# Interleaving divisions and back transposes by 512 tokens in a one-core convolution, attention and expert block

**Profiler page.** How to read it: one execution, slowest core, us unless ns; L and a number is a source line. 1 busy time by engine, 2 the same in 40 slices (tenths; PEclk the granted TensorE clock), 3 DMA queues, 4 the chain that set the end, 5 groups by cost and what they waited for, 6 DMA issues and landing times.

```text
span 249.9 us, 5663 instructions
## 1 busy us (share of the span) xinstructions
PE 189.8 (76%) x1869; PEld 167.6 (67%) x1869; DVE 179.9 (72%) x536; ACT 109.3 (44%) x242; POOL 142.5 (57%) x142
## 2 busy tenths in 40 slices
PE   0497999999899979677856302209999999999582
PEld 0343988998799969664643301108999999997482
DVE  2879999869439656497877897526989988895052
ACT  2574054000600072135788630807777777775000
POOL 3079960199989940000477777700787777778160
PEclk9999999999999999999976555556999999999757
DMA  6900019430400000900011115537577867871392
GB/s 180 398 0 1 3 45 424 173 138 3 169 1 3 0 5 0 341 5 3 21 55 53 53 55 128 180 76 262 185 264 254 263 217 250 288 245 54 117 302 105
DMA packets 22011, 33.24 MB, mean 133 GB/s; under 512 B 3384, under 2 KB 14176, under 8 KB 21328
## 3 DMA queue, kind: packets, MB, share of 16 engines
q1 hardware_dynamic: 17456, 26.10, 30.8%
q0 software_dynamic: 2272, 4.69, 5.4%
q10 hardware_dynamic: 2256, 2.10, 2.6%
HBM read 16.91 MB, written 6.73 MB: 95 GB/s over the span
## 4 chain that ended last, share of the span: by engine, by line
PE 53%; DVE 20%; POOL 11%; issue 7%; DMA 6%; ACT 2%; SPq 0%; ACTq 0%; POOLq 0%; DVEq 0%
PE ps L1045 20%; PE ps L998 11%; POOL rank_rows L458 6%; PE ps L1251 5%; POOL expert_rows L453 5%; DVE ar_ln L727 3%; PE ps L1072 3%; PE ps L1287 2%; PE ps L1255 2%; DMA ar_qf<-rank_rows 2%; DVE ar_u L703 2%; DMA ar_ln<-in_x_tok 2%; PE ps L1219 2%; PE ps L1027 1%; PE ps L1015 1%
## 5 line engine op out<-in xcount | busy, mean ns | idle before, releaser
L322 POOL TENSOR_TENSOR ar_t<-bandf,pwt 128x640 f32<-128x640 f32 (+1 forms) x48 | 50.5, 1094 | 27.3 <-PE ps L1045 15.6
L458 POOL DMA_INDIRECT rank_rows<-ar_t x39 | 45.3, 1161 | 25.3 <-ACT ar_t L472 14.9
L1045 PE MATMUL ps<-ar_x,ar_t 128*128 128x128 f32 (+2 forms) x480 | 55.5, 274 | 1.9 <-DVE ar_x L709 1.7
L1045 PEld LDWEIGHTS ps<-ar_x,ar_t 128*128 128x128 f32 x480 | 54.6, 191 | 3.4 <-issue 3.4
L453 POOL DMA_INDIRECT expert_rows<-ar_t,rt x32 | 31.0, 968 | 40.8 <-DVE ar_t L894 31.6
L998 PE MATMUL ps<-ar_ln 128*128 128x128 f16 x468 | 34.0, 225 | 0.8 <-issue 0.5
L998 PEld LDWEIGHTS ps<-ar_ln 128*128 128x128 f16 x468 | 30.6, 101 | 2.1 <-DVE ar_ln L951 1.5
L959 DVE SCALAR_TENSOR_TENSOR ar_t<-ar_t 128x512 f16<-128x512 f32 x39 | 27.0, 693 | 1.3
L472 ACT ACTIVATE ar_t<-ps 128x512 f32<-128x512 f32 x39 | 23.3, 597 | 9.3 <-PE ps L998 9.0
L1251 PE MATMUL ps<-w2p,ar_t 128*128 x312 | 25.5, 220 | 0.0
L472 ACT ACTIVATE ar_kv<-ps 128x512 f32<-128x512 f32 x16 | 8.9, 598 | 33.5 <-PE ps L1060 22.8
(11 more groups left out here) (136 smaller groups left out, 333.9 us busy)
## 6 DMA issues: line engine op xcount, KB each, us to landing
ar_ln<-w1p SPq DMA_DIRECT2D x39, 256.0 KB, 3.2
ar_t<-expert_rows SPq DMA_DIRECT2D x39, 65.0 KB, 2.9
w1raw<-in_w SPq DMA_DIRECT2D x1, 2048.0 KB, 8.5
ar_qf<-in_w1r SPq DMA_DIRECT2D x2, 1024.0 KB, 6.1
ar_kv<-in_w SPq DMA_DIRECT2D x1, 2048.0 KB, 8.2
bandf<-in_band SPq DMA_DIRECT2D x3, 640.0 KB, 6.5
ar_ln<-in_x_tok SPq DMA_DIRECT2D x4, 256.0 KB, 4.1
ar_u<-in_x_ch ACTq DMA_DIRECT2D x1, 1024.0 KB, 4.9
```

The source lines that it names most:

```text
L322: ins = engine.tensor_tensor(out[:, o, g0:g1], band, w.unsqueeze(2).unsqueeze(3).broadcast_to(shape), ALU.mult)
L458: pool.indirect_dma_start(back_d, bass.IndirectOffsetOnAxis(ap=meta[t % UX][:, 1:2].bitcast(U32), axis=0), yy[u], None).then_inc(s_ysc[u], 16)
L1045: ins = mm_(out[:, :, y0:y1], th[h % 2][:, at:at + P], xpv[ty][:, :, g, y0 + dy:y1 + dy], start=dy == 2, stop=dy == 1)
```

**Old kernel.**

- time, median of 3 runs: 252.5 us (251.83 to 254.24)
- profiled execution: time, span: 251.7 us, 249.9 us
- TensorE matmul busy: 189.8 us (76%)
- VectorE busy: 179.9 us (72%)
- GpSimd busy: 142.5 us (57%)
- ScalarE busy: 109.3 us (44%)
- chain that ended last: PE, DVE, POOL, issue: 53%, 20%, 11%, 7%

**Task.**

```python
# convolution and linear attention, heads of 16
qkv = conv(ln(x), w_qkv)                                  # 1x1, 384 channels
agg = conv(conv(qkv, w_dw, groups=384), w_pw, groups=48)  # 5x5 per channel, then grouped 1x1
q, k, v = split(concat([qkv, agg]))                       # 16 heads
q, k = relu(q), relu(k);  v = concat([v, 1])
vk  = einsum('bhds,bhes->bhde', v, k)
out = einsum('bhde,bhes->bhds', vk, q)
out = out[:, :, :-1] / (out[:, :, -1:] + 1e-15)           # the divisions
x   = x + batchnorm(conv(out, w_proj))
# mixture of experts, 8 experts, 2 of them per token
t = tokens(x)
probs = softmax(ln(t) @ W_g);  top_w, top_idx = top_k(probs, 2)
t = t + sum_k top_w[k] * (gelu(ln(t) @ w1[e_k] + b1[e_k]) @ w2[e_k] + b2[e_k])
```

**Modification.** The four second back transposes of q1 are split: two, then the first division, one, the second division, the residual of chunk 0, and the last one. The third and fourth divisions move behind the work of chunks 0 and 1. All numerators use the first pair of PSUM banks, so each waits for the division before. Gates are computed ahead of positions. ScalarE and TensorE orders follow.

```diff
-        PAIR = [0, 3, 0, 0]
...
             o_copy(0, (0,))
-            for c in range(CH):
-                q1_out(c)
+            q1_out(0)
+            q1_out(1)
             o_copy(0, (1,))
-            o_copy(1)
+            q1_out(2)
+            o_copy(1, (0,))
+            q1_out(3)
+            o_copy(1, (1,))
...
-            def back2(ty):
+            def back2(ty, chunks=range(CH)):
...
-                for c in range(CH):
+                for c in chunks:
...
             back1(11)
-            back2(2)
+            back2(2, (0, 1))
...
-                acc = pairs[PAIR[c]][:].rearrange("p (g w) -> p g w", g=2)[:, :, 0:2 * NW].rearrange("p g (t c) -> p g t c", c=NW)
+                acc = pairs[0][:].rearrange("p (g w) -> p g w", g=2)[:, :, 0:2 * NW].rearrange("p g (t c) -> p g t c", c=NW)
...
             norm1(0)
+            back2(2, (2,))
             norm1(1)
-            norm1(2)
             residual(0)
+            back2(2, (3,))
             for c in range(CH):
                 statistics(c)
                 choose(c)
                 if c:
                     scales(c)
+                gates(c)
                 positions(c)
-                gates(c)
                 if c + 1 < CH:
                     residual(c + 1)
-                if c == 0:
-                    norm1(3)
+                if c < 2:
+                    norm1(c + 2)
...
-                elif c >= 2:
-                    pe.wait_ge(s_o, (1, 3)[c - 2])
+                else:
+                    pe.wait_ge(s_o, c)
...
             def tokens(c):
                 pe.wait_ge(s_x2, c + 1)
-                if c < 2:
-                    pe.wait_ge(s_o, 2)
-                else:
+                if c >= 2:
                     pe.wait_ge(s_row0, (c - 1) * CT)
...
             back_to_channels(0, (0,))
             numerators1(0)
+            back_to_channels(0, (1,))
             numerators1(1)
-            back_to_channels(0, (1,))
-            numerators1(2)
             project(0)
             back_to_channels(1)
             tokens(0)
             logits(0)
             project(1)
+            numerators1(2)
             for c in range(CH):
                 prefix(c)
+                if c + 1 < CH:
+                    tokens(c + 1)
+                    logits(c + 1)
                 if c == 0:
                     numerators1(3)
                 if c + 2 < CH:
                     back_to_channels(c + 2)
-                if c + 1 < CH:
-                    tokens(c + 1)
-                    logits(c + 1)
-                if c + 2 < CH:
                     project(c + 2)
```

More of the change, by code:

```diff
@@ L1093, in numerators1 @@
                     pe.wait_ge(s_b1, 12)
-                elif c >= 2:
-                    pe.wait_ge(s_o, (1, 3)[c - 2])
+                else:
+                    pe.wait_ge(s_o, c)
                 for i in range(CT):
                     t = c * CT + i
-                    ins = mm_(ps[2 * PAIR[c] + i // 2][:, i % 2 * NW:(i % 2 + 1) * NW], q1[:, t * P:(t + 1) * P], aev[1][:, t // 2], start=True, stop=True)
+                    ins = mm_(ps[i // 2][:, i % 2 * NW:(i % 2 + 1) * NW], q1[:, t * P:(t + 1) * P], aev[1][:, t // 2], start=True, stop=True)
                 ins.then_inc(s_num, 1)
```

**After the run.** Change in run time: +3.3%.

| | before | after |
|---|---|---|
| median | 252.23 us (10 runs, 250.81 to 256.1) | 260.77 us (10 runs, 259.0 to 262.5) |
| ratio, 95% interval | | 1.0331 (1.0282 to 1.0379) |
| profiled execution: time, span | 251.7, 249.9 us | 260.74, 258.9 us |
| VectorE busy | 179.9 us | 178.5 us |
| TensorE busy | 189.8 us | 196.0 us |

The change makes the kernel 8.5 us slower. VectorE does no more work than before; it waits more. From here on the chunks of 512 tokens are called chunk 1 to chunk 4. The timeline of the kernel after, all engines at the end of the changed stretch, answers the earlier trace rows.

A forecast was written before the change was run, and what follows sets the result against it. VectorE's serial work of the four chunks was taken as the bound, not the scatters. 3.1 us late at the third chunk plus 1.0 gave 4.1, of which 3.8 was kept: 256.3 us, range 253.4 to 258.0.

The forecast's parts named there:

- What bounds the end: End of the changed stretch: VectorE's serial work of the four chunks, not the GpSimd scatters, delays TensorE's first transpose of expert rows.
- A first chunk 0.9 us earlier: Start of the chunks: a division follows the first two back transposes at once, so the first chunk starts about 0.9 us earlier.
- The second chunk 1.3 us late: Second chunk: moved divisions hold up ScalarE's copies, table load and root by about 1.7 us; chunk 1.3 us later than before.
- the 4.1 us summed in the prediction: Tables, weight halves and first transpose: 3.1 us late in the third chunk plus 1.0 behind the last; 3.8 kept.
- The third chunk another 1.8 us: Third chunk: copies, table load and root about 4 us later, projection of 3.74 us ahead of prefix sums; 3.1 us late.
- the last another 1.0: Chunks two to four: gates wait for exponentials that positions covered until now; 1.0 us more behind the last chunk.
- The table load of 1.28 us: ScalarE: a table load of 1.28 us before the root, which with copies and root comes later in chunks two and three.

**Why the prediction was wrong.**

The prediction said 256.3 us (253.4 to 258.0), slower; measured were 260.77 against 252.23 us. The direction and the path of the delay held; the gain in the first chunk didn't come, and the delay of the second was put far too small.

**Main cause of the outcome.** The third and fourth divisions moved into the chunk loop, and with them the transposes back to channels, ScalarE's copies and the projection, so that the second chunk's root and exponentials came late and VectorE stood 3.66 us for the one and 1.21 us for the other. With this part alone the kernel took 258.48 us against 252.61, 5.9 of the 8.5 us; with the two divisions put back in the change it took 256.51. Gates ahead of positions alone took 255.27 us, 2.7 us more than before. The slow TensorE clock lengthens what the new order holds up: with matmuls filling TensorE's waits in both kernels (granted clock 1.00 from 104 to 138 us) the change costs 4.5 us, so about 4 of the 8.5 us are the clock's.

**What bounds the end: right.** It was said that VectorE's serial work, through the low weight halves and TensorE's reading of its expert table, sets the start of the expert tiles, and not the scatters, as the chain of waits of before had it. In the profile after, expert rows were asked for at 169.52 us, the low halves ended at 172.69, and TensorE began at 177.65 us, 4.95 us behind the halves. With gates first alone the rows were asked for 0.8 us sooner than before (163.09 against 163.89), and TensorE began 2.4 us later (170.60 against 168.19).

**A first chunk 0.9 us earlier: failed.** Its statistics came 0.9 us later against the end of the convolution. The prediction had the two back transposes followed at once by a division and the first chunk's work behind it, and no term for the second division. With all numerators in one pair of banks, those of the second 512 tokens waited for the first division (until 110.16 us) and for the transposes behind it; they took 2.02 us and the transposes 1.12 us, with the granted clock at 0.50 from 110 to 112 us, and VectorE waited 2.02 us for them. With matmuls filling TensorE's waits (granted clock 1.00) that wait was 0.66 us and the statistics came 0.6 us earlier than before. The kernel with gates first alone had the same mean clock of 0.83 from 104 to 114 us with this part in its old order, so a fall there isn't tied to the new order alone; its statistics came only 0.1 us later than before.

**The second chunk 1.3 us late: the step that failed.** It was 5.5 us late. Part of that came with it, as the lag ahead of this chunk was 0.6 us where the prediction had a lead of 1.1; the chunk itself added 4.9 us in place of 2.4. The prediction had ScalarE's copies, table load and root come 1.7 us later there; against the end of the convolution the root came 5.8 us later (131.27 less 104.87, before 124.14 less 103.53). The larger part of the miss is the clock, for which the prediction had no term in this chunk: the order opened a wait of 2.05 us on TensorE, and the clock fell at about 123.7 us, during the transposes of the tokens. These and the logits, numerators, transposes back and projection sum to 10.4 us (0.81, 1.72, 2.16, 1.92, 3.78), where the change with its waits filled has 5.8 (0.60, 0.96, 1.17, 1.04, 1.98). The VectorE wait for the root was 3.66 us, with the filling 1.37. The rest is there at the fast level too: between the two filled kernels the lag behind this chunk was 2.6 us (ahead of it a lead of 0.5) and the root 2.9 us late, and VectorE waited 1.21 us more for the exponentials, a wait that the prediction's sum has only once, behind the last chunk. Filled at its own waits each, the change cost 4.5 us over the kernel before, close to the 4.1 us summed in the prediction. The Trainium skill's page TensorE: Matmul & The Clock Gate, Part 1: The HAM clock gate, says that the array runs at 1.2 GHz by default and at 2.4 GHz once it has been active. The traces agree with these two levels: at a granted clock of 0.50 four matmuls of the projection take 3.78 us, at 1.00 1.98.

**The third chunk another 1.8 us, the last another 1.0: right within a microsecond.** Measured were 1.2 (6.7 less 5.5) and 0.9. The last is the wait for exponentials that positions had covered, 0.94 us in each of chunks two to four when gates alone were moved. The table load of 1.28 us that the prediction counted behind the copies is 1.28 us in every trace. The Trainium skill's page ScalarE: Activation LUTs, section What ACT_TABLE_LOAD costs, gives 1283 ns for the load itself, which these traces confirm, and about 2.66 us for the whole switch with a drain, which they don't: in the second chunk after, the load began 0.01 us behind the copies (129.97, copies until 129.96) and the root 0.02 us behind the load. Moving the root ahead of the copies left 259.29 us, since the exponentials' table load and the projection stayed behind the late transposes.

**What stays open.** The interleaved start with one pair of banks was not run alone. With the filling it gained 0.6 us at the first chunk's statistics, in the change it lost 0.9, and in the change with the two divisions put back the tables came 2.0 us later than with gates alone; what it costs by itself isn't shown. From the low halves to TensorE's first transpose of expert rows it took 4.1 and 4.0 us in the kernel before, plain and filled, and 4.9 to 5.0 in the six others; that 0.9 us is in the measured times and its cause was not found. In those six the expert rows were asked for 2.3 to 3.3 us ahead of the end of the halves, in the two at most 0.2 us ahead. The 1.34 us ahead of the changed stretch are an early fall of the clock: 80 convolution matmuls took 10.82 us in place of 9.19, from 24 us on, in code that is that of before. The change with the root ahead had the same (10.81), the change filled or with the two divisions put back and all kernels with the old start had 9.19. How often it comes, and what it adds to the medians, isn't known.

**What to carry to other kernels.**

Work of a later tile that looks like slack, as the divisions of chunks three and four, may be what lets the next engine's queue run ahead: before delaying it, follow its result through every in-order queue up to what the next tile needs. Where a reorder opens waits on TensorE, work out what the work behind them would take at the lower clock as well. Put an independent piece, as positions, where the wait for another engine is, and ask what each piece covered before it is moved.

**What the runs showed of the hardware that was not expected.**

Matmuls of the identity in TensorE's waits, 54 in the kernel before and 72 in the change, cost nothing that the times show: the one took 251.19 us against 252.55 (ratio 0.993 to 1.000, so hardly clear of no change), the other 255.67 against 260.77. The granted clock stayed 1.00 from 104 to 138 us in both. And the chain of waits named the scatters for an end that VectorE's weight halves set: there the 2.43 us of "issue" between the rows' arrival (165.76) and the first transpose (168.19) were the end of TensorE's register loads, which its program places behind the wait for the halves (164.12).
